# Key and value weights loaded during the token experts, into a buffer that held route-stage rows

**Profiler page.** One profiled execution on the slowest core, in us unless ns is written; L12 is line 12 of the kernel. 1 busy time (PEld: TensorE's weight loads), 2 busy tenths in 40 slices (PEclk: granted clock), 3 DMA queues, 4 the chain that ended last, 5 costly groups with the idle time before them and its releaser, 6 DMA issues. The chain is left out here.

```text
span 2268.0 us, 35081 instructions
## 1 busy us (share of the span) xinstructions
PE 1983.6 (87%) x12074; PEld 1798.5 (79%) x12074; DVE 1257.3 (55%) x2856; ACT 975.8 (43%) x1866; POOL 389.5 (17%) x459
## 2 busy tenths in 40 slices
PE   4764999269997999999999999668799999979998
PEld 3653899157876988989889898557699999978998
DVE  5664555488845556465554555433566666644433
ACT  4762666134434434343343434221466666642111
POOL 0244332323100001010110101110221112212510
PEclk9875999679998999999999999879799999999999
DMA  6662665646424323231432312271776777739651
GB/s 187 182 123 68 190 183 162 175 149 201 157 106 147 108 85 58 69 72 35 86 57 69 72 35 49 48 172 32 247 234 228 239 244 242 235 136 253 185 154 37
DMA packets 150033, 312.29 MB, mean 138 GB/s; under 512 B 39456, under 2 KB 48192, under 8 KB 149898
## 3 DMA queue, kind: packets, MB, share of 16 engines
q1 hardware_dynamic: 103506, 218.51, 32.4%
q0 software_dynamic: 35040, 59.24, 10.6%
q10 hardware_dynamic: 11352, 32.76, 5.1%
HBM read 210.63 MB, written 99.62 MB: 137 GB/s over the span
## 5 line engine op out<-in xcount | busy, mean ns | idle before, releaser
L1811 ACT ACTIVATE q_ex<-q_qp,q_minus 128x376 f32<-128x376 f32 x128 | 73.2, 572 | 334.7 <-PE q_qp L80 334.7
L1884 DVE SCALAR_TENSOR_TENSOR q_sq<-q_qp,q_more,q_ex 128x376 f32<-128x376 f32 x128 | 77.9, 608 | 247.3 <-ACT q_ex L1814 247.1
L78 PE MATMUL ex_gu<-ex_x_hi,ex_w_hi 128*128 128x256 f32 x744 | 211.0, 284 | 3.8 <-issue 3.8
L80 PE MATMUL ex_gu<-ex_x_hi,ex_w_lo 128*128 128x256 f32 x744 | 211.1, 284 | 0.0
L79 PE MATMUL ex_gu<-ex_x_lo,ex_w_hi 128*128 128x256 f32 x744 | 210.3, 283 | 0.0
L78 PE MATMUL q_qp<-q_x_hi,q_wq_hi 128*128 128x376 f32 x512 | 171.7, 335 | 17.5 <-DMA q_kv_lo<-kv_lo 16.9
L79 PE MATMUL q_qp<-q_x_lo,q_wq_hi 128*128 128x376 f32 x512 | 171.6, 335 | 0.0
L80 PE MATMUL q_qp<-q_x_hi,q_wq_lo 128*128 128x376 f32 x512 | 171.6, 335 | 0.0
L78 PE MATMUL q_wp<-q_wo_hi,q_a_hi 128*125 128x512 f32 x384 | 164.1, 427 | 0.0
L79 PE MATMUL q_wp<-q_wo_lo,q_a_hi 128*125 128x512 f32 x384 | 153.3, 399 | 0.0
L80 PE MATMUL q_wp<-q_wo_hi,q_a_lo 128*125 128x512 f32 x384 | 152.5, 397 | 0.0
(11 more groups left out here) (421 smaller groups left out, 5909.1 us busy)
## 6 DMA issues: line engine op xcount, KB each, us to landing
ex_w_raw<-ffn_w SPq DMA_DIRECT2D x31, 1408.0 KB
ex_w_raw<-ffn_w SPq DMA_DIRECT2D x31, 512.0 KB
y<-ex_y ACTq DMA_DIRECT2D x31, 512.0 KB
tok_y<-te_y SPq DMA_DIRECT2D x27, 512.0 KB
tr_raw<-tok_w ACTq DMA_DIRECT2D x18, 448.0 KB, 6.9
xT_hi<-kv_x_hi SPq DMA_DIRECT2D x8, 752.0 KB
xT_lo<-kv_x_lo SPq DMA_DIRECT2D x8, 752.0 KB
q_x_hi<-xT_hi SPq DMA_DIRECT2D x8, 752.0 KB
```

Of the source, the lines that this page charges most:

```text
L78: eng.matmul(out, w_hi, x_hi, start=first, stop=False)
L80: return eng.matmul(out, w_lo, x_hi, start=False, stop=last)
L1811: a.activation(ex[:, z, :], qp[:, z, 0:BN], ACT.Relu, bias=minus[:, h:h + 1], scale=-1.0).then_inc(neg_done, 1)
L1884: v.scalar_tensor_tensor(out=sq[:], in0=qp[:, z, 0:BN], scalar=more[:, h:h + 1], in1=ex[:, z, :], op0=ALU.add, op1=ALU.max).then_inc(sq_do ...
```

**Starting point.**

| what | value |
|---|---|
| median of three runs | 2271.0 us |
| the profiled execution | 2269.64 us |
| its span in the profile | 2268.0 us |
| TensorE busy | 1983.6 us (87%) |
| VectorE busy | 1257.3 us (55%) |
| ScalarE busy | 975.8 us (43%) |
| GpSimd busy | 389.5 us (17%) |
| mean granted TensorE clock | 0.934 |

**Reference program.**

```python
# token experts: T = 3000 rows of 640
nx = ln(x, ln_pre_g, ln_pre_b)                      # (3000, 640)
shared = swiglu(nx, shared_w12, shared_w3)          # hidden 128, out 512
probs = softmax(nx @ router_w.T + router_b)         # 8 experts, top 2
routed = sum over the two experts of w * swiglu(nx, experts_w12[e], experts_w3[e])
h = ln(shared + routed, ln_post_g, ln_post_b)       # (3000, 512)
# attention: keys and values of the normalised rows
xn = layernorm(h)
k = xn @ Wk.T + bk ; v = xn @ Wv.T + bv             # 512 x 512 weights each
kv = einsum(elu(k) + 1, v)                          # per batch and head, then queries
```

**Modification.** The two weight loads move from ScalarE's queue in the join phase to SyncE's queue in the expert phase, after the stores of pairs 4 and 6. Their buffer now lives through all three phases; in the route phase two of the three token-row buffers and the rank table lie in it. The shared expert's split weights move from the weights held over both phases into route-only tiles. In the join phase, the split of the weights and the making of the bias rows come ahead of the first batch on ScalarE and VectorE.

```diff
@@ route phase
-        xns = [sb(f"xn{z}", [TP, BT, K1]) for z in range(XR - 1)] + [xn_last]
+        xns = list(xn_early[0:2]) + [xn_last]
+        shared_w = [sb("s1_hi", [P, KT1 * 256], F32R)[:], sb("s1_lo", [P, KT1 * 256], F32R)[:],
+                    sb("s2_hi", [P, D], F32R)[:], sb("s2_lo", [P, D], F32R)[:]]
-        upper = sb("upper", [TP, TP])
+        upper = xn_early[2]
@@ expert phase, SyncE
                 if i + IR < NS:
                     load_ids(i + IR)
+                if i in (4, 6):
+                    sp.dma_start(kvw[:, i // 2 - 2],
+                                 (wk, wv)[i // 2 - 2].rearrange("(k p) n -> p k n", p=P)).then_inc(kvw_in, 16)
@@ join phase
-        w_raw = sb("w_raw", [P, 2, KT, D])
+        w_raw = kvw
@@ join phase, ScalarE
-            for i in range(BT):
-                act.wait_ge(y_in[i], 32)
-            act.dma_start(w_raw[:, 0], wk.rearrange("(k p) n -> p k n", p=P)).then_inc(w_in, 16)
-            act.dma_start(w_raw[:, 1], wv.rearrange("(k p) n -> p k n", p=P)).then_inc(w_in, 16)
...
             a.preload_act_table_set("natural_log_exp_and_others")
+            act.wait_ge(w_in, 32)
+            for j in range(2):
+                a.activation(w_hi[:, j], w_raw[:, j], ACT.Copy).then_inc(whi_done, 1)
             act.wait_ge(pads, 11)
-            root(0)
             act.wait_ge(bias_in, 32)
             act.wait_ge(more_done, 1)
             a.activation(bias_hi[:], bias[:], ACT.Copy).then_inc(bhi_done, 1)
-            act.wait_ge(w_in, 32)
-            for j in range(2):
-                a.activation(w_hi[:, j], w_raw[:, j], ACT.Copy).then_inc(whi_done, 1)
+            root(0)
             root2(0)
@@ join phase, VectorE
-            for t in range(BT):
-                combine(0, t)
-            variance(0)
             dve.wait_ge(pads, 11)
             dve.wait_ge(bias_in, 32)
             v.tensor_scalar(bias[:, 0, :], bias[:, 0, :], 1.0, None, ALU.add).then_inc(more_done, 1)
-            dve.wait_ge(post_in, 64)
-            finish(0)
-            variance2(0)
             for j in range(2):
                 dve.wait_ge(whi_done, j + 1)
                 v.tensor_tensor(w_lo[:, j], w_raw[:, j], w_hi[:, j].bitcast(F32), ALU.subtract).then_inc(wlo_done, 1)
-            scale2(0)
             dve.wait_ge(bhi_done, 1)
             link(v.tensor_scalar(bias[:], bias[:], pick[:, 0:1], None, ALU.mult))
             v.scalar_tensor_tensor(out=rows2[0:2], in0=bias_hi[:].bitcast(F32), scalar=pick[:, 1:2], in1=bias[:],
                                    op0=ALU.mult, op1=ALU.add).then_inc(rows_done, 1)
+            for t in range(BT):
+                combine(0, t)
+            variance(0)
+            dve.wait_ge(post_in, 64)
+            finish(0)
+            variance2(0)
+            scale2(0)
             split_x(0, range(KT))
```

More of the change, by code:

```diff
@@ L118, in tok_route_phase @@
 def tok_route_phase(nc, x_src, w, router, router_b, ln_g, ln_b, ident_dram, upper_dram, wts, routes, xn_d, ids_d,
-                    shared_d, acc, xn_last):
+                    shared_d, acc, xn_last, xn_early):
     NB, XR, RW = 2, 3, 2
@@ L248, in parts @@
             c, slot = ORDER[i // 2], i % RW
-            f_hi, f_lo = (w[:, c].rearrange("p k n -> p (k n)") for w in (w1_hi, w1_lo))
+            if c == E:
+                f_hi, f_lo, d_hi, d_lo = shared_w
+            else:
+                f_hi, f_lo = (w[:, c].rearrange("p k n -> p (k n)") for w in (w1_hi, w1_lo))
+                d_hi, d_lo = w2_hi[:, c], w2_lo[:, c]
             if i % 2 == 0:
@@ L252, in parts @@
             left = KT1 * 256 - HALF
-            return [(f_hi[:, HALF:], f_lo[:, HALF:], raw[:, slot, 0:left]), (w2_hi[:, c], w2_lo[:, c], raw[:, slot, left:])]
+            return [(f_hi[:, HALF:], f_lo[:, HALF:], raw[:, slot, 0:left]), (d_hi, d_lo, raw[:, slot, left:])]
         def through(i):
@@ L389, in shared_half @@
                     pe.wait_ge(xlo_done, b * KT1 + k + 1)
-                    mm = three(pe, gu[:, half, 0:BN], w1_hi[:, E, k, half * P:(half + 1) * P],
-                               w1_lo[:, E, k, half * P:(half + 1) * P], x_hi[:, b % 2, k, :], x_lo[:, b % 2, k, :],
+                    mm = three(pe, gu[:, half, 0:BN], shared_w[0][:, k * 256 + half * P:k * 256 + (half + 1) * P],
+                               shared_w[1][:, k * 256 + half * P:k * 256 + (half + 1) * P], x_hi[:, b % 2, k, :], x_lo[:, b % 2, k, :],
                                k == 0, k == KT1 - 1)
@@ L401, in down @@
                     tk = slice(t * TP, (t + 1) * TP)
-                    three(pe, dn[0:TP, t, :], h_hi[:, tk], h_lo[:, tk], w2_hi[:, E, :], w2_lo[:, E, :], True,
+                    three(pe, dn[0:TP, t, :], h_hi[:, tk], h_lo[:, tk], shared_w[2], shared_w[3], True,
                           True).then_inc(dn_full, 1)
@@ L776, in token_rows, with tok_expert_phase @@
     link(v.tensor_copy(row, rowf[:]))
-def tok_expert_phase(nc, xn_d, ids_d, y_d, wts, routes, ln_g, ln_b, ident_dram, shared_d, held_h, base_in):
+def tok_expert_phase(nc, xn_d, ids_d, y_d, wts, routes, ln_g, ln_b, ident_dram, shared_d, held_h, base_in,
+                     wk, wv, kvw, kvw_in):
     NS = TNU // 2
@@ L1009, in _, with join_phase @@
             keep(NS - 1)
-def join_phase(nc, y_d, shared_d, post_g, post_b, routes, wk, wv, bk, bv, ident_dram, h_d, xT_hi_d, xT_lo_d, kv_hi_d,
+def join_phase(nc, y_d, shared_d, post_g, post_b, routes, kvw, w_in, bk, bv, ident_dram, h_d, xT_hi_d, xT_lo_d, kv_hi_d,
                kv_lo_d, held_h, base_in):
@@ L1065, in join_phase @@
         bias_in = sem("bias_in")
-        w_in = sem("w_in")
         y_in = [sem(f"y_in{i}") for i in range(R)]
@@ L2696, in build @@
         held_h = [acc[:], xn_last[:].rearrange("p t k -> p (t k)")[:, 0:BT * D].rearrange("p (t d) -> p t d", d=D)]
+        kvw = ctx.enter_context(nc.sbuf_tensor("kv_w_raw", [P, 2, D // P, D], F32))
+        xn_early = [kvw[0:TP, z].rearrange("p k n -> p (k n)")[:, 0:BT * K1].rearrange("p (t k) -> p t k", k=K1)
+                    for z in range(2)]
+        xn_early.append(kvw[0:TP, 0].rearrange("p k n -> p (k n)")[:, BT * K1:BT * K1 + TP])
         sems = ctx.enter_context(Semaphores(nc))
+        kvw_in = sems.new("kv_w_in")
         base_in = [sems.new(f"kv_base_in{z}") for z in range(4)]
         with ExitStack() as held:
[L2700 to L2703, removed]
+            wts = (held.enter_context(nc.sbuf_tensor("tk_w1_hi", [P, E, KT1, 256], F32R)),
+                   held.enter_context(nc.sbuf_tensor("tk_w1_lo", [P, E, KT1, 256], F32R)),
+                   held.enter_context(nc.sbuf_tensor("tk_w2_hi", [P, E, D], F32R)),
+                   held.enter_context(nc.sbuf_tensor("tk_w2_lo", [P, E, D], F32R)))
             tok_route_phase(nc, x, tok_w, tok_router, tok_router_b, ln_pre_g, ln_pre_b, ident, upper, wts, routes,
-                            tok_xn, tok_ids, tok_shared, acc, xn_last)
+                            tok_xn, tok_ids, tok_shared, acc, xn_last, xn_early)
             tok_expert_phase(nc, tok_xn, tok_ids, tok_y, wts, routes, ln_pre_g, ln_pre_b, ident, tok_shared,
-                             held_h, base_in)
-        join_phase(nc, tok_y, tok_shared, ln_post_g, ln_post_b, routes, wk, wv, bk, bv, ident, h1, xT_hi, xT_lo,
+                             held_h, base_in, wk, wv, kvw, kvw_in)
+        join_phase(nc, tok_y, tok_shared, ln_post_g, ln_post_b, routes, kvw, kvw_in, bk, bv, ident, h1, xT_hi, xT_lo,
                    kv_hi, kv_lo, held_h, base_in)
```

**Estimate beforehand.** The join phase's start was taken as bound by one batch's chain between VectorE and ScalarE, not throughput. 2271.0 - 8.4 (chain) + 0.5 (expert phase) = 2263 us, 2259 to 2267.5 eight times in ten.

**Effect.** The kernel needs nearly the same time, 0.43% less.

The change takes the kernel from 2270.61 to 2258.11 us (medians of six runs each); the ratio is 0.9957, with an interval of 0.9939 to 0.9976, so about 9.8 us less (5.4 to 13.9). The two medians are 12.5 us apart, which lies in that interval; what follows goes by the ratio. The median after the change lies 0.9 us under the low end of the range that was predicted. The profiled execution's span falls from 2268.0 to 2257.2 us.

A forecast was written before the change was run, and what follows sets the result against it.

The forecast's parts named there:

- The chain of the first batch: Join phase's start: without load wait and splits, VectorE resumes the second normalisation at about 448.0 instead of 456.39, saving 8.4 us.
- the rest of the kernel moves up with the first batch: After the join phase's first batch: all later batches gain the 8.4 us, as VectorE and TensorE keep the same order.
- The expert phase's price: Expert phase: 2.1 MB more to load while TensorE is busy 40.00 of 40 us; 0.5 us allowed.
- the two loads at about 20 us together: Expert phase: the free third of DMA share, beside a share of 0.64, takes the loads in about 20 us.
- The feared rival: Expert phase: 1 MB bursts delay gathers or stores 6 us or more, 14 us lost, about 2277 us; slower: 0.05.
- the first gathers' use is not delayed by the splits put ahead of it: Join phase's start: some 7 us of splits and bias rows fit VectorE's 17.56 us idle before 430.50, so no delay.

**Why the prediction was right, and where it was short.**

**The chain of the first batch, forecast as 8.4 us: right.** The prediction said that ScalarE and VectorE sat behind the weight load and the splits between the second variance and the normalisation's scale. In the traces that piece takes 9.77 us before the change and 1.44 after, 8.33 us less. This is the main cause of the outcome, 8.3 of the 9.8 us. With the loads early but the order of before it takes 5.05 us in both traces. So 4.72 us are the load's wait with the high halves behind it, and 3.61 us the low halves on VectorE.

**That the rest of the kernel moves up with the first batch: right, and shown.** When the low halves were made three more times in their old place, the stretch from the phase's start to the first key product grew by 13.3 us against the change's and the time by 10.8 us (medians 2269.34 and 2258.58 on one chip), so most of such a delay reaches the end. The traces agree: from the first key product to the end of the span the kernel takes 1803.8 us before the change, 1805.1 and 1803.9 in two traces after it, and 1804.0 with the extra low halves.

**The expert phase's price, allowed as 0.5 us: none was seen.** Where the loads ran, TensorE was busy 39.99 of 40 us against 40.00 before, at a granted clock of 1.00, with the DMA share up from 0.64 to 0.77. A price of 0.5 us could not be told from the scatter of the next phase's start, 5.5 us over eight traces. The forecast put the two loads at about 20 us together, an estimate; they landed 5.6 and 6.2 us after their issue. The feared rival, two bursts that starve the gathers and let the clock fall, did not come about.

**That the first gathers' use is not delayed by the splits put ahead of it: right, but the term was taken as zero and is a gain.** This is the step that made the forecast short. From the phase's start to the second variance the kernel took 30.39 us before and 28.90 after: the first sum of gathered rows began 11.19 instead of 13.69 us after the phase's start, and 1.0 us of that was lost again on the way. It is no accident of two traces: three traces with the splits ahead of the first batch and the loads in the expert phase show 28.67 to 28.90 us, four with the splits between the batch's steps, as before, 29.92 to 31.13. Why the first rows came sooner was not tried by itself.

The forecast's sum, -8.4 + 0.5 = -7.9 us, becomes -8.3 - 1.5 = -9.8 us by the two traces, and the ratio of the times, 0.9957, gives 9.8 us less. That they meet to the tenth is luck: the ratio's interval, 5.4 to 13.9 us, holds both sums, so it is the traces and not the times that show the forecast to be short. By the ratio the kernel lands at 2261.2 us from the forecast's base of 2271.0, inside the predicted 2259 to 2267.5. That the median, 2258.1 us, lay 0.9 us below comes from the mis-sized terms and from executions of one kernel scattering by some 9 us (2255.7 to 2264.7 for the change), of which a median of six keeps a part.

**What did not cause it.** The profiled execution also began the join phase 2.3 us earlier than before the change. That is scatter: with the buffers and the expert phase of before and only the join phase altered, it began at 412.33 us, earlier still. The new buffers with everything else as before took 2267.21 us against 2265.94, ratio 0.9995. Nor was it enough to issue the loads at the very start of the join phase, with the splits ahead of the first batch: they competed with the gathers, the splits waited for them until 19.2 us after the phase's start, and the kernel was slower than before, ratio 1.0018. The early issue with the order of before was not tried.

**Open.** How much of the time the order alone is worth: one comparison of early loads with the order of before gave 0.9952 (five runs), another, beside the change at 0.9960, gave 0.9976, and the intervals of these last two overlap (0.9946 to 0.9974 and 0.9960 to 0.9991). The traces put it at 5 to 6 us of the stretch, the second comparison's medians at 3.6 us. By the times alone the order might be worth nothing; it is the traces that show its 3.61 us in the chain.

**What to carry to other kernels.**

Where one batch goes alone through a chain of engines, look for work between two of its steps that does not depend on it, and for idle time of the same engine ahead of the chain: 8.3 us went by moving two splits and the load they need. Here the load cost nothing that could be seen in a phase with transfer time to spare and TensorE as its bound; the same load issued at the head of the phase that waits for gathers, with the splits behind it, made things worse. And compare stretches from a phase's own first instruction, since the phase's start scattered by 5.3 us (411.27 to 416.61) among five traces in which the phases ahead of it ran the same code.

**What the hardware showed besides.**

The gathers' issue on GpSimd and the splits on VectorE now overlap. Timeline of GpSimd's issues of the second, third and fourth gather after the change:

```profile
417.77 1.19 POOL L1184 DMA_INDIRECT kv_ys<-tok_y,tk_row  x1 [0.31 <-issue]
...
419.27 2.39 POOL L1184 DMA_INDIRECT kv_ys<-tok_y,tk_row  x1 [0.30 <-issue]
...
421.97 1.90 POOL L1184 DMA_INDIRECT kv_ys<-tok_y,tk_row  x1 [0.30 <-issue]
```

While VectorE subtracted two SBUF operands (418.30 to 422.80 us) an issue took 2.39 and 1.90 us instead of 1.2; the two other traces with that order and the loads in the expert phase show the same (2.38 or 2.39, then 1.89 or 1.90). The Trainium skill, page "SBUF — State Buffer", section "Who interferes with whom", states that a VectorE instruction with two SBUF inputs contends with a GpSimd instruction that reads SBUF; these rows fit that, but not every such pair does. In the trace of the kernel before, two sums of two SBUF operands overlap one issue, which still took 1.19 us:

```profile
433.71 1.19 POOL L1175 DMA_INDIRECT kv_ys<-tok_y,tk_row  x1 [0.30 <-issue]
433.89 0.69 DVE L1353 TENSOR_TENSOR tk_acc<-tk_acc,kv_ys 125x512 f32<-125x512 f32 x1 [1.24 <-DMA kv_ys<-tok_y,tk_row]
434.62 0.69 DVE L1355 TENSOR_TENSOR tk_acc<-tk_acc,kv_ys 125x512 f32<-125x512 f32 x1
```

Yet the first tile came sooner: from its first gather's issue to its first sum 9.43 to 10.46 us in these three traces, 11.44 to 13.12 in the four with the old order. Busy time from 10.5 to 15.5 us after the phase began, first of the kernel before and then after the change (the last two numbers are DMA share and GB/s):

```profile
427.31:432.31 5.00, 0.00 (x0) 0.00 (x0) 1.74 (x3) 0.00 (x0) 2.49 (x3) 0.50 1.05 186
```

```profile
424.97:429.97 5.00, 0.00 (x0) 0.00 (x0) 3.96 (x6) 0.00 (x0) 4.08 (x4) 0.50 0.51 138
```

With the issues spread out, the DMA share there is 0.51 instead of 1.05. That fewer gathers in flight let the first one finish sooner is the reading that fits; it was not tried by itself.
